# Loading the Q/K projection panels with one transfer on SyncE's queue instead of two halves on SyncE's and ScalarE's

## The chip, the cores and the metric

One Trainium2 chip, all 8 NeuronCores, one batch element on each core; the cores exchange nothing. The metric is the device time of the slowest core in microseconds. In the profile PE is TensorE, DVE is VectorE, ACT is ScalarE, POOL is GpSimd, SP is SyncE. All data are float32.

## What is computed

A transformer block on x of shape (8, 4096, 1024): a causal single-head attention with a query width of 64, then a feed-forward layer with weights that are fake-quantized to 8 bits and a rank-16 addition.

```python
def reference(x, Wq, Wk, Wv, W_fc, b_fc, A_fc, B_fc, W_proj, b_proj, A_proj, B_proj):
    x = x + attn(_layernorm(x), Wq, Wk, Wv)
    x = x + ffn(_layernorm(x), W_fc, b_fc, A_fc, B_fc, W_proj, b_proj, A_proj, B_proj)
    return x

def attn(X, Wq, Wk, Wv):
    Q = X @ Wq
    K = X @ Wk
    V = X @ Wv
    scores = jnp.einsum('btd,bsd->bts', Q, K)
    scores = jnp.where(causal[None, :, :], scores, -jnp.inf)
    return jax.nn.softmax(scores / math.sqrt(64), axis=2) @ V

def ffn(h, ...):
    h = qat_lora_linear(h, W_fc, b_fc, A_fc, B_fc)
    h = jax.nn.gelu(h, approximate=False)
    return qat_lora_linear(h, W_proj, b_proj, A_proj, B_proj)
```

`qat_lora_linear` multiplies by the weight rounded to 255 levels of its largest magnitude, and adds the bias and 2 * (x A^T) B^T.

## The kernel before

Each core works on 4096 rows of 1024 numbers. A small scheduler (`Prog.emit`) writes one instruction list for each engine, in the order in which the program emits; engines and DMA queues run their lists strictly in order, and a wait is placed where a buffer (`Buf`) has an earlier writer or reader. A DMA stands in the list of the engine that issues it: `dma("sync", ...)` on SP, `dma("scalar", ...)` on ACT between ACT's own activations, `dma("gpsimd", ...)` on POOL.

The program has three parts. In the first, two generators alternate (L447 to L455): three steps of `gen_prep`, then one of `gen_p1ab`. `gen_prep` (L266) prepares the feed-forward weights, first w1 (W_fc), then w2 (W_proj): it loads 512 KB pieces over ACT's queue to find the maximum, then loads each piece again, rounds it on DVE (L321, L324, L327), transposes it on PE in eight chunks with the low-rank addition, evicts each chunk on ACT (L338) and stores it over POOL. Each of these later steps issues two loads on ACT's queue, behind the evictions of the step before: 8 KB of bfcB or bprB, and 512 KB of wfc or wpr.

`gen_p1ab` (L387) first takes 32 tiles of x, one a step: layernorm, eight transposes into A4, the product with Wv, and for every second tile a store of the transposed 256 rows, 128 x 2048, to the scratch tensor yt. After that it goes over 16 panels p of yt, one a step (L425 to L445). A panel is loaded back into A4 (p even) or A5 (p odd), and 16 calls of `mm` with 256 columns, eight with the chunks of Wq (`swq`) and eight with those of Wk (`swk`), form Q and K of the panel. Each call stands in the trace as two matmuls, so that a panel is 16 matmuls `ps<-A,swq` and 16 `ps<-A,swk`. DVE copies the results to AW (L442). The loads of panels 0 to 11 stand among the last quantizing steps of w2; panels 12 to 15 follow each other with nothing between.

The panel load consists of two DMAs of 512 KB: columns 0 to 1023 over SP's queue, columns 1024 to 2047 over ACT's. A4 is tracked as four buffers and A5 as two, and each matmul names the one that its chunk c lies in, `bb_[c * nb // 8]`, so that chunks 0 to 3 wait for the SP half and chunks 4 to 7 for the ACT half. A panel's load may start once the matmuls of the panel two before have read the same half of the same buffer.

A barrier ends the first part. The second is attention (32 row tiles, L550 on), the third the feed-forward layer. Neither touches yt.

All matmuls stand on line 212 in the trace, all PE transposes on line 217 and all DMA issues on line 205, since helpers record them; they are told apart by the names of their tiles.

Of the kernel before, what the change touches and what calls it, by code (L numbers as in the profile page):

```python
# [119 lines left out]
def build_program(T):  # L120
# [27 lines left out]
    yt_h = nc.dram_tensor("yt", [T // 256 * 128, 2048], F32, kind="Internal").ap()  # L148
# [44 lines left out]
    bPS = [Buf(f"ps{i}") for i in range(8)]  # L193
# [7 lines left out]
    byt = [Buf(f"yt{i}") for i in range(T // 256)]  # L201
    by2 = [Buf(f"y2_{i}") for i in range(NT)]

    def dma(eng, dst, src, reads, writes, extra=()):
        return P.emit(eng, lambda e, s, _d=dst, _s=src: e.dma_start(out=_d, in_=_s),
                      reads=reads, writes=writes, dma=True, extra=extra)

    def mm(out, lhsT, rhs, start, stop, reads, writes, extra=(), is_tr=None):
        return P.emit("tensor",
                      lambda e, s, _o=out, _l=lhsT, _r=rhs, _st=start, _sp=stop,  # L210
                      _tr=is_tr:
                      e.matmul(_o, _l, _r, start=_st, stop=_sp, is_transpose=_tr),  # L212
                      reads=reads, writes=writes, extra=extra)

    def tr(out, in_, idn, reads, writes, extra=()):
        return P.emit("tensor",
                      lambda e, s, _o=out, _i=in_, _d=idn: e.transpose(_o, _i, _d),  # L217
                      reads=reads, writes=writes, extra=extra)

    def vop(fn, reads, writes, extra=()):  # L220
        return P.emit("vector", fn, reads=reads, writes=writes, extra=extra)
# [131 lines left out]
    def emit_ln(xslot, bslot):  # L353
        vop(lambda e, s, _x=xslot: e.reduce_sum(stc(c_sum), _x, AX.X),
            [bslot], [bST[c_sum]])
        sop(lambda e, s, _x=xslot: e.activation(psum[7][:, 0:512], _x[:, 0:512],
                                                AF.Square, accum_out=stc(c_sq)),
            [bslot], [bPS[7], bST[c_sq]])
        sop(lambda e, s, _x=xslot: e.activation(psum[7][:, 0:512], _x[:, 512:1024],
                                                AF.Square, accum_out=stc(c_tm)),  # L360
            [bslot], [bPS[7], bST[c_tm]])
        vop(lambda e, s: e.tensor_add(stc(c_sq), stc(c_sq), stc(c_tm)),
            [bST[c_sq], bST[c_tm]], [bST[c_sq]])
        vop(lambda e, s: e.tensor_scalar_mul(stc(c_m), stc(c_sum), 1.0 / D),
            [bST[c_sum]], [bST[c_m]])
        vop(lambda e, s: e.tensor_mul(stc(c_tmp), stc(c_m), stc(c_m)),
            [bST[c_m]], [bST[c_tmp]])
        vop(lambda e, s: e.scalar_tensor_tensor(
            stc(c_var), stc(c_sq), 1.0 / D, stc(c_tmp), ALU.mult, ALU.subtract),
            [bST[c_sq], bST[c_tmp]], [bST[c_var]])  # L370
        sop(lambda e, s: e.activation(stc(c_tm), stc(c_var), AF.Sqrt,
                                      bias=stc(c_eps)),
            [bST[c_var], bST[c_eps]], [bST[c_tm]])
        vop(lambda e, s: e.reciprocal(stc(c_r), stc(c_tm)),
            [bST[c_tm]], [bST[c_r]])
        vop(lambda e, s: e.scalar_tensor_tensor(
            stc(c_nmr), stc(c_m), -1.0, stc(c_r), ALU.mult, ALU.mult),
            [bST[c_m], bST[c_r]], [bST[c_nmr]])
        sop(lambda e, s, _x=xslot: e.activation(_x, _x, AF.Identity,  # L379
                                                bias=stc(c_nmr), scale=stc(c_r)),  # L380
            [bST[c_nmr], bST[c_r], bslot], [bslot])
# [5 lines left out]
    def gen_p1ab():  # L387
        wv_src = bass.AP(wv_h.tensor, 0, [[D, 128], [128 * D, ND], [1, D]])
        dma("sync", AW[:], wv_src, [], list(bAW))
        for p in range(NPAN):  # L390
            for tt in range(2):
                t = 2 * p + tt
                xs = A5[:, 1024 * (t % 2):1024 * (t % 2) + 1024]
                bxs = bA5[t % 2]
                dma("sync", xs, x_h[128 * t:128 * t + 128, :], [], [bxs])
                emit_ln(xs, bxs)
                for c in range(ND):
                    tb = c % 2
                    tr(psum[tb][:, 0:128], xs[:, 128 * c:128 * c + 128], ident[:],
                       [bxs, bident], [bPS[tb]])  # L400
                    vop(lambda e, s, _c=c, _tt=tt, _tb=tb: e.tensor_copy(  # L401
                        A4[:, 256 * _c + 128 * _tt:256 * _c + 128 * _tt + 128],
                        psum[_tb][:, 0:128]),
                        [bPS[tb]], [bA4[(256 * c + 128 * tt) // 512]])
                for hh in range(2):
                    vb = 2 + hh
                    for c in range(ND):
                        mm(psum[vb][:, 0:512],
                           A4[:, 256 * c + 128 * tt:256 * c + 128 * tt + 128],
                           AW[:, 1024 * c + 512 * hh:1024 * c + 512 * hh + 512],  # L410
                           c == 0, c == ND - 1,
                           [bA4[(256 * c) // 512],
                            bAW[(1024 * c + 512 * hh) // 512]],
                           [bPS[vb]])
                    vop(lambda e, s, _t=t, _hh=hh, _vb=vb: e.tensor_copy(  # L415
                        A1[:, 1024 * _t + 512 * _hh:1024 * _t + 512 * _hh + 512],
                        psum[_vb][:, 0:512]),
                        [bPS[vb]], [bA1[(1024 * t + 512 * hh) // 512]])
                if tt == 1:
                    dma("gpsimd", yt_h[128 * p:128 * p + 128, :], A4[:],  # L420
                        [bA4[0], bA4[1], bA4[2], bA4[3]], [byt[p]])
                yield
        pnl = [A4, A5]
        bpnl = [[bA4[0], bA4[1], bA4[2], bA4[3]], [bA5[0], bA5[1]]]
        for p in range(NPAN):  # L425
            pb_ = pnl[p % 2]
            bb_ = bpnl[p % 2]
            nb = len(bb_)
            dma("sync", pb_[:, 0:1024], yt_h[128 * p:128 * p + 128, 0:1024],
                [byt[p]], bb_[:nb // 2])  # L430
            dma("scalar", pb_[:, 1024:2048], yt_h[128 * p:128 * p + 128, 1024:2048],
                [byt[p]], bb_[nb // 2:])
            for qk in range(2):
                bank = 2 + qk
                wsb, bwsb = (swq, bswq) if qk == 0 else (swk, bswk)
                dst, bdst = (qT, bqT) if qk == 0 else (kT, bkT)
                for c in range(ND):
                    mm(psum[bank][0:64, 0:256], wsb[:, DQ * c:DQ * c + DQ],
                       pb_[:, 256 * c:256 * c + 256], c == 0, c == ND - 1,
                       [bwsb, bb_[c * nb // 8]], [bPS[bank]])  # L440
                aw_lo = (4096 * qk + 256 * p) // 512
                vop(lambda e, s, _p=p, _d=dst, _b=bank: e.tensor_copy(  # L442
                    _d[:, 256 * _p:256 * _p + 256], psum[_b][0:64, 0:256]),
                    [bPS[bank]], [bdst, bAW[aw_lo]])
            yield  # L445

    _SENT = object()  # L447
    gp, g1 = gen_prep(), gen_p1ab()
    ap_, a1_ = True, True
    while ap_ or a1_:  # L450
# [336 lines left out]
```

How the kernel before makes its waits and increments, by code:

```python
        def run(engobj, sems, _waits=waits, _build=build, _sem=sem, _amt=amt):  # L87
            for s, v in _waits:
                engobj.wait_ge(sems[s], v)
            ins = _build(engobj, sems)
            ins.then_inc(sems[_sem], _amt)
# [21 lines left out]
            def run(engobj, sems, _waits=waits):  # L113
                for s, v in _waits:
                    engobj.wait_ge(sems[s], v)
# [628 lines left out]
            @block.gpsimd  # L744
            def _(eng):
                for run in P.sched["gpsimd"]:
                    run(eng, sems)
                for s, v in final_st:
                    eng.wait_ge(sems[s], v)
```

## Time and profile before

| | us |
|---|---|
| median of the 2 runs | 7514.57 (7450.74 and 7578.40) |
| the profiled execution | 7453.63 |
| span of its slowest core | 7451.8 |
| spans of all cores | 7425.1 to 7451.8 |
| TensorE matmul busy | 6277.8 (84% of the span) |
| VectorE busy | 1089.9 (15%) |
| ScalarE busy | 640.2 (9%) |
| DMA, mean over the span | 91 GB/s |

The profile is that of the slowest core. Times of a view count from the start of the span. A busy time is the sum over instructions, and a wait in the views below is the time that an engine stood still before an instruction, put down to what released it last.

### The profile page before, as it was taken

The page shows a single profiled execution, that of the slowest core. Times are in us where ns is not written, and L with a number is a line of the kernel's source. Part 1 is how long each engine was busy: PE and PEld are TensorE (multiplying, and loading weights), DVE is VectorE, ACT ScalarE, POOL GpSimd, SP SyncE. Part 2 cuts the span into 40 slices and gives each one's busy share as a digit, 9 for nine tenths or more (in the row PEclk, how much of TensorE's full clock was granted, in tenths as well). Part 3 has the DMA queues.
Part 4 walks back from the last instruction along what each step waited for, and adds up shares of the span by engine and source line. Part 5 has one row for each costly group of instructions (what it writes and reads, how often), then busy time and mean ns, then how long its engine had stood idle before and what let it go on. Part 6 is the DMA issues. An engine that isn't in the chain of part 4 may idle for free.

```text
span 7451.8 us, 47796 instructions; the slowest of 8 cores (7425.1 to 7451.8 us)
## 1 busy us (share of the span) xinstructions
PE 6277.8 (84%) x14779; PEld 2843.9 (38%) x14779; DVE 1089.9 (15%) x2747; ACT 640.2 (9%) x1475; POOL 139.5 (2%) x244
## 2 busy tenths in 40 slices
PE   5666666666677888888879999999999999999999
PEld 2233332333333333333334444444444444444444
DVE  3311113211133233232230000000000000000000
ACT  1011110011111111111000011000000000000000
POOL 0000000000000000000000000000000000000000
PEclk8756657755578878888879999999999999999999
DMA  3221122222221000000021111111116555565555
GB/s 108 82 66 57 54 74 85 77 77 72 77 82 48 31 31 26 17 26 17 32 91 43 55 45 43 57 43 49 50 51 202 200 199 205 185 215 199 200 201 179
DMA packets 236566, 679.96 MB, mean 91 GB/s; under 512 B 36273, under 2 KB 102097, under 8 KB 230178
## 3 DMA queue, kind: packets, MB, share of 16 engines
q1 hardware_dynamic: 134786, 281.75, 11.7%
q10 hardware_dynamic: 66976, 210.60, 8.5%
q0 software_dynamic: 34560, 184.56, 6.1%
q8 instruction: 128, 2.10, 0.1%
q14 instruction: 116, 0.95, 0.0%
HBM read 509.04 MB, written 167.77 MB: 91 GB/s over the span
## 4 chain that ended last, share of the span: by engine, by line
PE 78%; DVE 9%; DMA 5%; issue 4%; ACT 3%; DVEq 0%; ACTq 0%; SPq 0%; POOL 0%; POOLq 0%
PE ps L212 75%; PE ps L217 3%; ACT A L546 2%; DMA A<-wpr 1%; DMA A<-w2t 1%; DMA A<-wfc 1%; DVE A L528 1%; DVE stats L281 1%; DVE stats L536 1%; DMA A<-yt 1%; DVE A L324 1%; DVE A L327 1%; DVE A L584 1%; DVE A L321 1%; ACT A L379 1%
## 5 line engine op out<-in xcount | busy, mean ns | idle before, releaser
L212 PE MATMUL ps<-A 128*128 128x512 f32 (+1 forms) x7232 | 3202.6, 590 | 1.9 <-DVE A L564 0.9
L212 PEld LDWEIGHTS ps<-A 128*128 128x128 f32 (+1 forms) x7232 | 1426.0, 211 | 1541.4 <-issue 1539.4
L212 PE MATMUL ps<-A,AW 128*128 128x512 f32 x4096 | 1780.3, 597 | 63.3 <-DMA A<-w2t 26.7
L212 PEld LDWEIGHTS ps<-A,AW 128*128 128x128 f32 x4096 | 781.4, 191 | 1062.0 <-issue 1062.0
L217 PE MATMUL ps<-identt,A 128*128 128x128 f32 (+2 forms) x1105 | 365.7, 360 | 584.8 <-ACT A L379 287.3
L704 DVE TENSOR_TENSOR A<-ps,A 128x512 f32<-128x512 f32 x64 | 44.2, 690 | 3464.4 <-PE ps L212 3461.0
L217 PEld LDWEIGHTS ps<-identt,A 128*128 128x128 f32 (+2 forms) x1105 | 171.2, 162 | 885.3 <-issue 880.4
L212 PE MATMUL ps<-AW,A 128*128 128x512 f32 x1024 | 507.8, 660 | 0.0
L212 PE MATMUL ps<-identt,A 128*128 128x128 f32 x512 | 238.6, 466 | 302.9 <-DVE A L327 302.9
L212 PE MATMUL ps<-AW 64*128 64x512 f32 (+3 forms) x288 | 239.4, 995 | 173.1 <-DVE A L528 147.2
L212 PEld LDWEIGHTS ps<-AW,A 128*128 128x128 f32 x1024 | 219.4, 218 | 269.4 <-issue 269.4
L652 ACT ACTIVATE AW<-ps,sbfc 128x512 f32<-128x512 f32 x256 | 176.1, 688 | 1694.3 <-PE ps L212 1392.2
L564 DVE COPY A<-ps 128x128 f32<-128x128 f32 x528 | 151.2, 291 | 745.4 <-PE ps L217 745.0
L212 PEld LDWEIGHTS ps<-identt,A 128*128 128x128 f32 x512 | 92.0, 180 | 422.3 <-issue 421.2
L338 ACT ACTIVATE A<-ps 128x128 f32<-128x128 f32 x512 | 142.1, 278 | 1215.8 <-PE ps L212 1215.8
L212 PEld LDWEIGHTS ps<-AW 64*128 64x128 f32 x288 | 80.2, 304 | 311.9 <-issue 311.9
L546 ACT ACTIVATE A<-A,stats 128x512 f32<-128x512 f32 (+2 forms) x144 | 111.5, 774 | 226.8 <-DVE stats L541 191.1
L466 ACT ACTIVATE ps<-A 128x512 f32<-128x512 f32 x32 | 19.2, 601 | 1099.1 <-DVE A L584 1099.1
L415 DVE COPY A<-ps 128x512 f32<-128x512 f32 x64 | 44.3, 692 | 467.9 <-PE ps L212 399.9
L212 PE MATMUL ps<-A,swq 128*64 128x256 f32 x256 | 90.3, 519 | 17.7 <-DMA A<-yt 17.7
L401 DVE COPY A<-ps 128x128 f32<-128x128 f32 x256 | 74.7, 292 | 115.8 <-PE ps L217 108.2
L315 DVE TENSOR_SCALAR A<-ps 16x128 f32<-16x128 f32 x64 | 17.6, 275 | 480.4 <-PE ps L217 480.4
(84 smaller groups left out, 1286.9 us busy)
## 6 DMA issues: line engine op xcount, KB each, us to landing
A<-w2t SPq DMA_DIRECT2D x256, 512.0 KB, 5.2
A<-w2t ACTq DMA_DIRECT2D x256, 512.0 KB, 4.4
hT<-AW POOLq DMA_DIRECT2D x32, 2048.0 KB, 7.1
AW<-hT SPq DMA_DIRECT2D x512, 128.0 KB, 3.5
A<-wfc ACTq DMA_DIRECT2D x64, 512.0 KB, 4.2
A<-x SPq DMA_DIRECT2D x64, 512.0 KB, 3.3
A<-wpr ACTq DMA_DIRECT2D x64, 512.0 KB, 4.7
y<-A POOLq DMA_DIRECT2D x64, 512.0 KB, 2.9
```

The source lines that it names most:

```text
L212: e.matmul(_o, _l, _r, start=_st, stop=_sp, is_transpose=_tr),
L217: lambda e, s, _o=out, _i=in_, _d=idn: e.transpose(_o, _i, _d),
L281: vop(lambda e, s, _sl=sl: e.tensor_reduce(stc(c_ptm), _sl, AX.X, ALU.max, apply_absolute_value=True), [bpL[u % 3]], [bST[c_ptm]])
L321: vop(lambda e, s, _sl=sl: e.tensor_single_scalar(pqa, _sl, stc(c_wsi), ALU.mult), [bpL[u % 3], bST[c_wsi]], [bpqa])
L324: vop(lambda e, s: e.tensor_scalar(pqa, pqa, stc(c_cg), stc(c_cg), ALU.add, ALU.subtract), [bpqa, bST[c_cg]], [bpqa])
L327: vop(lambda e, s, _c=c_ws: e.tensor_single_scalar(pqa, pqa, stc(_c), ALU.mult), [bpqa, bST[c_ws]], [bpqa])
L338: sop(lambda e, s, _cc=cc, _tb=tb: e.activation(pstage[:, 128 * _cc:128 * _cc + 128], psum[_tb][:, 0:128], AF.Identity), [bPS[tb]], [bpstage])
L379: sop(lambda e, s, _x=xslot: e.activation(_x, _x, AF.Identity, bias=stc(c_nmr), scale=stc(c_r)), [bST[c_nmr], bST[c_r], bslot], [bslot])
L401: vop(lambda e, s, _c=c, _tt=tt, _tb=tb: e.tensor_copy(A4[:, 256 * _c + 128 * _tt:256 * _c + 128 * _tt + 128], psum[_tb][:, 0:128]), [bPS[ ...
L546: sop(lambda e, s, _kt=kt, _w=w, _a=acc: e.activation(Pbuf[:, 512 * _kt:512 * _kt + _w], Pbuf[:, 512 * _kt:512 * _kt + _w], AF.Exp, bias=s ...
L564: vop(lambda e, s, _kc=kc, _tb=tb: e.tensor_copy(A7[:, 128 * (_kc % 4):128 * (_kc % 4) + 128], psum[_tb][:, 0:128]), [bPS[tb]], [bA7[kc % 4]])
L652: sop(lambda e, s, _fc=fc, _p=p, _hb=hb: e.activation(hbuf[:, 512 * _p:512 * _p + 512], psum[_hb][:, 0:512], AF.Gelu, bias=sbfc[:, _fc:_fc ...
```

## The change

Each panel is loaded by one DMA of 1 MB on SP's queue. The matmuls of the panel name all buffers of the panel as read, not only the one in which their chunk lies.

```diff
@@ -425,11 +425,7 @@
         for p in range(NPAN):
             pb_ = pnl[p % 2]
             bb_ = bpnl[p % 2]
-            nb = len(bb_)
-            dma("sync", pb_[:, 0:1024], yt_h[128 * p:128 * p + 128, 0:1024],
-                [byt[p]], bb_[:nb // 2])
-            dma("scalar", pb_[:, 1024:2048], yt_h[128 * p:128 * p + 128, 1024:2048],
-                [byt[p]], bb_[nb // 2:])
+            dma("sync", pb_[:], yt_h[128 * p:128 * p + 128, :], [byt[p]], bb_)
             for qk in range(2):
                 bank = 2 + qk
                 wsb, bwsb = (swq, bswq) if qk == 0 else (swk, bswk)
@@ -437,7 +433,7 @@
                 for c in range(ND):
                     mm(psum[bank][0:64, 0:256], wsb[:, DQ * c:DQ * c + DQ],
                        pb_[:, 256 * c:256 * c + 256], c == 0, c == ND - 1,
-                       [bwsb, bb_[c * nb // 8]], [bPS[bank]])
+                       [bwsb] + bb_, [bPS[bank]])
                 aw_lo = (4096 * qk + 256 * p) // 512
                 vop(lambda e, s, _p=p, _d=dst, _b=bank: e.tensor_copy(
                     _d[:, 256 * _p:256 * _p + 256], psum[_b][0:64, 0:256]),
```

## Rows read from the trace of the kernel before

**Rows 1.** Span and mean granted TensorE clock of the slowest core, from the cores.

```profile
core 0: 7451.8 us, clock 0.855
```

**Rows 2.** Stretches: length, busy PE PEld DVE ACT POOL (count), PEclk, DMA share, GB/s.

```profile
1419.00:2080.00 661.00, 444.97 (x1316) 257.46 (x1317) 96.78 (x167) 71.06 (x256) 28.38 (x32) 0.60 0.24 75
2080.00:7451.00 5371.00, 4930.89 (x11380) 2152.52 (x11380) 641.66 (x1770) 402.75 (x770) 85.28 (x160) 0.93 0.28 97
```

**Rows 3.** Waits of TensorE, 1410 to 2080: us in total, times, longest.

```profile
PE ps L217 <- DMA A<-bprB: 41.3, 20, 2.6
PE ps L212 <- DMA A<-yt: 17.7, 12, 2.3
```

**Rows 4.** The chain that ended last, panels 10 and 11: start, us, what.

```profile
2016.60 5.05 DMA A<-yt
...
2041.25 4.13 DMA A<-yt
```

**Rows 5.** Timeline of TensorE, panel 0, then panel 3: start, us, instructions, [wait before].

```profile
1434.86 3.67 PE L212 MATMUL ps<-A,swq 128*64 128x256 f32 x8
1440.26 3.65 PE L212 MATMUL ps<-A,swq 128*64 128x256 f32 x8 [1.72 <-DMA A<-yt]
1443.69 3.92 PE L212 MATMUL ps<-A,swk 128*64 128x256 f32 x16
...
1615.51 1.91 PE L212 MATMUL ps<-A,swq 128*64 128x256 f32 x8 [0.84 <-DMA A<-yt]
```

**Rows 6.** Timeline and one stretch (columns as rows 2) at the start of panel 10.

```profile
2016.07 3.25 PE L212 MATMUL ps<-A,swq 128*64 128x256 f32 x7
2016.58 0.28 ACT L338 ACTIVATE A<-ps 128x128 f32<-128x128 f32 x1 [1.14 <-PE ps L212]
2016.60 0.33 ACTq L205 DMA_DIRECT2D A<-yt  x1
2017.07 0.34 ACTq L205 DMA_DIRECT2D A<-bprB  x1
...
2016.00:2018.00 2.00, 2.00 (x6) 1.15 (x6) 0.00 (x0) 0.28 (x1) 0.55 (x1) 0.50 0.12 41
```

**Rows 7.** Timeline of TensorE in panels 12 to 14, and panel 12's stretch.

```profile
2050.71 3.62 PE L212 MATMUL ps<-A,swq 128*64 128x256 f32 x16
2054.17 3.62 PE L212 MATMUL ps<-A,swk 128*64 128x256 f32 x16
...
2064.53 1.67 PE L212 MATMUL ps<-A,swq 128*64 128x256 f32 x7
...
2050.71:2057.62 6.91, 6.91 (x34) 1.00 0.46 151
```

**Rows 8.** Panels 0 to 11 as stretches: us, PE busy, PEclk, DMA share, GB/s.

```profile
1494.31:1505.88 11.57, 10.68 (x33) 0.65 0.46 144
...
1610.99:1620.81 9.82, 8.98 (x34) 0.80 0.53 174
...
1784.53:1798.18 13.65, 11.89 (x33) 0.58 0.41 124
...
sum 136.22, PE 118.52; mean PE 9.88
```

**Rows 9.** ACT's panel loads issued from 2051 to 2058: duration ns, first and last start.

```profile
L205 ACTq DMA_DIRECT2D A<-yt x2: 326/326/326, 2051.0 to 2057.9; - x2
```

**Rows 10.** DMA issues of the whole span: count, KB each, median us from issue to landing.

```profile
A<-wpr ACTq DMA_DIRECT2D x64, 512.0 KB, 4.7
...
yt<-A POOLq DMA_DIRECT2D x16, 1024.0 KB, 5.9
...
A<-yt SPq DMA_DIRECT2D x16, 512.0 KB, 3.7
A<-yt ACTq DMA_DIRECT2D x16, 512.0 KB, 4.7
AW<-wv SPq DMA_DIRECT2D x1, 4096.0 KB, 23.1
```

## The prediction

> **What bounds the kernel now.** I read the cores first: the profiled execution took 7453.6 us, of which 7451.8 are the span of the slowest core, so 1.8 us lie around it [rows 1]. Three stretches divide that core; the last two are shown [rows 2]. Up to 1419 the layernorm and the V product run, from 1419 to 2080 the stretch that the edit touches, and the last 5371 us (attention and the feed-forward layer) keep TensorE busy for 4931 us at a granted clock of 0.93. The edited code does nothing outside the second stretch, which is 661 us, 9% of the span. Two per cent of the time, about what a measurement of this kernel can tell from no change, is 149 us. The reader can see already that the edit would have to move more than a fifth of its own stretch to be seen.
>
> Inside the stretch the waits of TensorE come next [rows 3]. It stands 41.3 us on the small bprB load of the quantizing steps, and 17.7 us, 12 times, on the panel load that is edited. The chain of waits runs through that load: at 2016.60 5.05 us of it and at 2041.25 4.13 us, each handing over to matmuls [rows 4]. So the wait is on the path that sets the end, and not beside it.
>
> The timeline shows how it arises [rows 5]. Panel 0 starts its matmuls at 1434.86, because the first half came early over SP's queue: eight matmuls, then 1.72 us of waiting for the second half. ACT issues that second half only after its last eviction (L338); in panel 10 the eviction begins at 2016.58, half a microsecond after the panel's matmuls began at 2016.07, and the issue follows directly [rows 6]. The load then takes 4 to 5 us while half a panel of work is 3.4 us. Twelve panels (0 to 11) stand among quantizing steps that way; the last four follow each other directly, at 6.91 us each, with no wait [rows 7]. (Matmuls are counted here as the trace has them, 32 to a panel, the first eight on SP's half.)
>
> **The change, part by part.** *The ACT half moves to SP.* In the quantizing panels SP has only these loads to issue. Its wait is for the matmuls of the panel two before: panel 1 ends at 1505.88, and panel 3, which uses the same buffer, starts at 1610.99 [rows 8]. The load has 105 us; whatever 1 MB takes, it is there. The 12 waits should go. Their full size is more than the 17.7 us: on the low clock eight matmuls count 3.67 us from first start to last end, but from start to start 3.43 us (1440.26 to 1443.69 [rows 5]), so each wait breaks the row of matmuls by its own length and 0.24 us more: 17.7 + 12 x 0.24 = 20.6 us.
>
> *The clock.* A break of the matmuls is not worth its length alone. At 1440.26 eight matmuls take 3.43 us (0.429 us each), and in the tail sixteen take 3.46 us (2054.17 minus 2050.71, 0.216 us each, granted clock 1.00 [rows 5, 7]): the two levels, 1.2 and 2.4 GHz. A panel entirely on the high level is 6.91 us, on the low level 32 x 0.429 = 13.7 us. The twelve panels together take 136.2 us [rows 8]. Of that 12 x 6.91 = 82.9 us is work on the high level and 20.6 us are the breaks; the remaining 32.7 us are what the low level costs, half of the time spent on it, which is therefore 65 us, 5.4 us a panel. The panels differ: panel 3 (9.82 us) runs only its first eight on the low level, panel 6 (13.65 us, mean clock 0.58) almost everything [rows 5, 8]. What happens to this term when the break goes is not shown by the trace, so I bound it. If the clock rises at the same moment after the panel's start as before, the matmuls that fill the break run on the low level and give back half of it: 10.3 us are gained. If every panel rose as early as panel 3 (9.82 - 6.91 - 1.1 for its break = 1.8 us lost to the low level), twelve panels would take 12 x 8.7 = 104 us: 32 us gained. I take the value between, the low-level time unchanged, which gives the 20.6 us themselves; it is nearest to the rows, since six panels have a mean clock of 0.79 or more, panel 3 with 0.80 among them, and argue for the gain at the early end, and six have 0.76 or less, panels 1 and 6 among them, and argue for the late end [rows 8].
>
> The Trainium skill bears on this term ("TensorE: Matmul & The Clock Gate", Part 1: The HAM clock gate): the slow clock is the default, sustained activity releases it, and idling throttles it again. By that rule a panel without a break would leave the low level sooner than before, and the sum would go to the bound of 32 us, 7422 us in all, where the value that I take gives 7433. The trace bears it out for the six panels like panel 3 and not for the six like panel 6.
>
> *One DMA of 1 MB in place of two of 0.5 MB.* In the quantizing panels its length is hidden as above. The cover is gone only in the tail, panels 13 to 15, whose load can go out when the panel two before has finished. Before, ACT's half went out at 2057.9 for panel 14, whose first matmul is at 2064.53 [rows 7, 9], so 6.6 us ahead, and SP's half had gone out before that. Now the whole load waits for the last reader and goes out at about 2057.9. What 1 MB on one queue takes is not shown for a load; the nearest rows are 3.7 us for 0.5 MB on SP, 5.9 us for a 1 MB store (yt from POOL), and 23.1 us for the 4 MB of wv, 5.8 us for each MB [rows 10]. I take 5.8: it lands 0.8 us before its use, cost nothing. The lower bound is 3.7 us, also nothing; the upper bound, twice the ACT half's 4.7 us, is 9.4 us, 2.8 us late, three times: 8.4 us.
>
> *The coarse dependency.* The first matmul of a panel now waits for all of it, not the first half. In the quantizing panels all of it is there long before; in the tail this is the same 0.8 us of room. Behind a late panel TensorE holds everything else in order; nothing else is queued on SP but the next panel, the mask and x.
>
> *Issue slots.* ACT loses 16 issues of 0.33 us. In panel 10 bprB follows at 2017.07 [rows 6], and wpr after it; they leave some 0.4 us earlier. Both are needed only after the panel's matmuls, 10 to 14 us on, and wpr takes 4.7 us [rows 10], so nothing is gained. Without the panel as cover a step waits for them about 2 us (bprB 41.3 us in 20 waits [rows 3]), but those steps are not touched.
>
> **Sum.** 12 breaks -20.6 us, low clock 0 (between +10.3 and -11.4), tail 0 (up to +8.4), issue slots 0. 7453.6 - 20.6 = 7433 us, 0.3% faster. The lower of the two runs shown (7450.7) stands 3 us under the profiled execution, the higher (7578.4) 125 us above it, for which this profile has no row; the forecast is for a run like the profiled one.
>
> **Rivals.**
> 1. *Half of the gain:* the clock rises at the same moment as before. For it: six panels stay low until well after the break. 7453.6 - 10.3 = 7443 us.
> 2. *The clock rises sooner:* each panel loses to the low level only what panel 3 does. For it: the six panels like panel 3; against it: the quantizing transposes before a panel are continuous too and stay low (clock 0.50 in panel 10's first 2 us [rows 6]). 7453.6 - 32 = 7422 us. By the rule of the Trainium skill quoted above ("TensorE: Matmul & The Clock Gate", Part 1) this would be the likelier case.
> 3. *The clock stays low through the panel,* the case on the other side: without the break TensorE would go through all 32 matmuls at 0.429 us, 12 x 13.7 = 164 us in place of 136, so 7482 us. It decides from the point where the low-level time of a panel passes 5.4 + 2 x 20.6 / 12 = 8.8 us on average. For it: panel 6 spent about 9.5 us there (13.65 - 6.91 - a break of about 2 us, doubled); against it: panels 1 and 3, of 11.57 and 9.82 us, rose sooner [rows 8].
> 4. *The tail stalls on the one queue:* at 9.4 us a load gives back 8.4 us, 7441 us. It would cancel the gain only at 6.6 + 20.6 / 3 = 13.5 us for 1 MB, more than twice what the wv load shows for each MB.
> 5. *Nothing moves,* because SP's load still lands late: 7454 us. Against it: 105 us of room.
>
> **How the numbers follow.** Chances: forecast 0.60 (own range 7427 to 7439), rival 1 0.15, rival 2 0.15, rival 3 0.04, rival 4 0.04, rival 5 0.02. The range starts at rival 2 less a few us of scatter between executions, 7415. At its top it passes rival 3 (7482) and takes in a median of which half is a run like the higher one: 7443 + 128 / 2 = 7507, since the two runs shown lie 128 us apart. None of these cases moves 149 us. The whole cost of breaks and low clock in the edited panels is 136.2 - 82.9 = 53 us, the most that could be won; a loss of 149 us would need each of the 16 panels to take 9 us more. Hence faster by over 2% 0.01, within 2% 0.98, slower by over 2% 0.01.
>
> **What would show it.** Right: TensorE's 12 waits on the panel load are gone; the panel's 32 matmuls stand in one piece; the twelve panels sum to about 116 us; the loads go out on SP as soon as the panel two before has ended; the last four panels stay at 6.91 us; the other two stretches keep their 1419 and 5371 us. Wrong: a wait on the panel load in the tail (rival 4), twelve panels at 126 us or more with a late rise of the clock (rivals 1 and 3), or a difference in the last stretch, to which I give no cause.

## The result, and the profile after

| | before | changed |
|---|---|---|
| median of all runs, us | 8115.44 (7450.74 to 8491.98, 11 runs) | 7907.05 (7405.36 to 8395.46, 13 runs) |
| profiled execution, us | 7453.63 | 7411.08 |
| span of its slowest core | 7451.8 | 7407.4 |
| mean span of its eight cores | 7437.8 | 7395.9 |

In many executions of any version the cores of one die or of both show a lower granted clock and the time grows by up to 14%, so the two medians cannot be read against each other, and the ratio and all comparisons below use only the executions, or the cores, without it. That ratio is 0.9946, with an interval of 0.993 to 0.9962: 0.54% faster, about 40 us, and by the bound of 2% no change that counts.

Three stretches of the slowest cores, core 0 before and core 5 of the changed kernel, cut at the first panel's first matmul and at the issue of the attention's mask. The columns are length, PE busy (instructions), PEclk, DMA share, GB/s. Before:

```profile
0.00:1434.86 1434.86, 911.84 (x2112) 0.69 0.22 75
1434.86:2079.85 644.99, 434.97 (x1288) 0.60 0.25 77
2079.85:7451.80 5371.95, 4931.01 (x11380) 0.93 0.28 97
```

Changed:

```profile
0.00:1437.05 1437.05, 912.19 (x2113) 0.69 0.23 76
1437.05:2042.66 605.61, 413.87 (x1288) 0.62 0.25 80
2042.66:7407.40 5364.74, 4925.43 (x11380) 0.93 0.28 97
```

The middle stretch lost 39 us with the same 1288 matmuls in it. The other two differ by 2 and 7 us; over the eight cores of each execution the last stretch lies between 5355 and 5373 us before and between 5349 and 5368 us after, so its mean difference of 2.9 us is inside what the cores differ among themselves.

The waits of TensorE there, changed kernel, 1410 to 2044 (total us, times, longest), to be held against [rows 3]:

```profile
PE ps L217 <- DMA A<-bprB: 42.3, 20, 2.7
PE ps L217 <- DVE stats L284: 2.3, 1, 2.3
PE ps L212 <- issue: 1.6, 1, 1.6
```

The row for the panel load is gone. Panel 3 in TensorE's timeline, against [rows 5], stands in one piece, sixteen matmuls with Wq and sixteen with Wk:

```profile
1602.98 5.03 PE L212 MATMUL ps<-A,swq 128*64 128x256 f32 x16
1607.84 3.62 PE L212 MATMUL ps<-A,swk 128*64 128x256 f32 x16
1611.39 0.28 PE L217 MATMUL ps<-identt,A 128*16 128x128 f32 x1
```

Panels 0 to 11 as stretches (length, PE busy, PEclk, DMA share, GB/s), against [rows 8]:

```profile
1437.05:1446.49 9.44, 9.44 (x33) 0.74 0.37 112
...
1602.98:1611.39 8.41, 8.41 (x33) 0.83 0.42 126
...
1820.31:1829.28 8.97, 8.97 (x34) 0.78 0.39 120
...
sum 105.33, PE 105.33; mean PE 8.78
```

Their sum went from 136.2 to 105.3 us. PE busy equals the length in each, so nothing is left to wait for, and the mean clock of a panel is 0.74 to 0.83 where it was 0.58 to 0.85. That is 31 of the 39 us. The other 8 us are in the quantizing steps between the panels, whose own instructions and loads the edit does not touch. The first of the three steps behind a panel became shorter: here from 2 us to 6 us after panel 8 ended, before and then changed.

```profile
1914.18:1916.18 2.00, 0.30 (x1) 0.79 0.00 0
1916.18:1918.18 2.00, 2.00 (x7) 0.50 0.00 0
```

```profile
1886.08:1888.08 2.00, 0.29 (x2) 1.00 0.97 406
1888.08:1890.08 2.00, 2.00 (x9) 0.75 0.16 57
```

Before, the clock had fallen to its low level when the step's transposes began, 3.7 us after the panel; now it is still on the high level, and in the second window nine matmuls run in place of seven.

In the tail the single load does what was estimated. The three loads issued from 2012 to 2030, us from issue to landing:

```profile
L205 SPq DMA_DIRECT2D A<-yt x3: 319/320/320, 2013.8 to 2027.6; - x3
...
DMA to landing us min/median/max: 5.1/5.6/6.0
```

### The profile page after: what moved, and what is told of

Its sections match the earlier page's. It is cut to its first block, busy times and chain, and to the rows that moved or that the text cites. A ratio compares the mean times of both kernels' runs of the same rounds, so it can differ in the third digit from the quotient of the medians.

```text
span 7407.4 us, 47743 instructions; the slowest of 8 cores (7379.1 to 7407.4 us)
## 1 busy us (share of the span) xinstructions
PE 6251.5 (84%) x14779; PEld 2836.3 (38%) x14779; DVE 1087.4 (15%) x2747; ACT 639.9 (9%) x1475; POOL 139.5 (2%) x244
## 4 chain that ended last, share of the span: by engine, by line
PE 79%; DVE 9%; DMA 5%; issue 4%; ACT 3%; DVEq 0%; ACTq 0%; SPq 0%; POOL 0%; POOLq 0%
PE ps L212 76%; PE ps L217 3%; ACT A L542 2%; DMA A<-wpr 1%; DMA A<-wfc 1%; DMA A<-w2t 1%; DVE A L524 1%; DVE stats L281 1%; DVE stats L532 1%; DVE A L324 1%; DVE A L327 1%; DVE A L580 1%; DVE A L321 1%; ACT A L379 1%; DVE A L629 0%
## 5 line engine op out<-in xcount | busy, mean ns | idle before, releaser
L560 DVE COPY A<-ps 128x128 f32<-128x128 f32 x528 | 151.3, 291 | 745.9 <-PE ps L217 745.7
L401 DVE COPY A<-ps 128x128 f32<-128x128 f32 x256 | 74.7, 292 | 115.9 <-PE ps L217 108.9
L629 DVE COPY A<-ps 128x128 f32<-128x128 f32 x256 | 65.0, 290 | 119.9 <-PE ps L217 119.6
```

Source lines behind the costliest of these rows:

```text
L401: vop(lambda e, s, _c=c, _tt=tt, _tb=tb: e.tensor_copy(A4[:, 256 * _c + 128 * _tt:256 * _c + 128 * _tt + 128], psum[_tb][:, 0:128]), [bPS[ ...
L560: vop(lambda e, s, _kc=kc, _tb=tb: e.tensor_copy(A7[:, 128 * (_kc % 4):128 * (_kc % 4) + 128], psum[_tb][:, 0:128]), [bPS[tb]], [bA7[kc % 4]])
```

## The experiments

Theory 1: the second half, issued on ACT behind the evictions of the step before, breaks the row of matmuls in twelve panels; the break costs its own length and sets back the moment at which the clock rises, in the panel and behind it. Rival A: the form of the load counts, one transfer and one wait. Rival B: ACT's freed queue and the emptier DMA engines give the 8 us between the panels. Rival C: the new period of a panel and its three steps, 55.0 us from start to start where it was 58.1, happens to fit some rhythm of the clock.

All numbers of the table are read from TensorE's timeline: the stretch from panel 0's first matmul to the first matmul of attention, cut into panels and the steps between them, as means over as many cores as the second column counts. The last column is the time that TensorE stands before panels 1 to 11, and panels 11 to 15 are taken with what follows them up to attention. Cores of one kernel lie within 1 to 10 us of each other, most within 6, so a few us can be told apart here where the whole time cannot.

| kernel | cores | stretch | panels 0 to 10 | panels 11 to 15 | steps between | waits before panels 1 to 11 |
|---|---|---|---|---|---|---|
| before | 8 | 646.2 | 125.6 | 40.6 | 480.0 | 0 |
| changed | 8 | 608.0 | 98.2 | 38.3 | 471.5 | 0 |
| e1, two halves on SP | 4 | 608.7 | 99.1 | 38.2 | 471.4 | 0 |
| e5, halves one panel ahead | 6 | 610.3 | 101.8 | 38.0 | 470.5 | 0 |
| e4, changed with another load on ACT | 8 | 612.4 | 97.8 | 41.3 | 473.3 | 0 |
| e2, coarse waits only | 6 | 675.4 | 103.6 | 38.3 | 478.9 | 54.6 |
| e3, one load on ACT | 6 | 681.2 | 101.6 | 39.9 | 475.0 | 64.7 |
| e6s, short break by VectorE | 6 | 621.0 | 106.3 | 38.8 | 475.9 | 0 |
| e6l, long break by VectorE | 6 | 648.2 | 125.5 | 41.2 | 481.4 | 0 |
| e7r, delay between panels | 8 | 645.8 | 103.8 | 39.3 | 502.7 | 0 |
| e7x, long delay between panels | 6 | 660.8 | 102.2 | 38.2 | 520.5 | 0 |
| e8, all preparation loads on SP | 4 | 552.1 | 99.8 | 38.2 | 414.2 | 0 |
| e9, e8 with two stage buffers | 6 | 538.4 | 103.5 | 38.2 | 396.7 | 0 |

**Which part of the change does it.** The queue alone, without merging and without the coarse waits:

```diff
-            dma("scalar", pb_[:, 1024:2048], yt_h[...],
+            dma("sync", pb_[:, 1024:2048], yt_h[...],
                 [byt[p]], bb_[nb // 2:])
```

> The kernel before, but the second half of each panel is issued on SP too: two DMAs of 512 KB, each half with its own wait, as before. Theory 1 (the late half on ACT's queue breaks the panel, and the break sets the rise of the clock back): like the changed kernel, ratio to before about 0.9946, no wait of TensorE on the panel load, panels 0 to 11 together about 105 us. Rival A (the single 1 MB transfer and the single wait are what counts): no better than 0.998, panels near 136 us.

Measured: stretch 608.7 us, no wait on the panel load. That is the changed kernel within 1 us. Moving the second half is the whole effect that can be seen; one transfer or two makes no difference beyond that.

The coarse waits alone, loads as before:

```diff
-                       [bwsb, bb_[c * nb // 8]], [bPS[bank]])
+                       [bwsb] + bb_, [bPS[bank]])
```

> The kernel before with one part of the change: every matmul of a panel names all of the panel's buffers, while the loads stay in two halves on SP and ACT. TensorE then stands before the panel, not in it. Theory 1: a wait of about 5.3 us before each of 12 panels, but the 32 matmuls in one piece, 8.8 us a panel as in the changed kernel; panel and wait about 14.1 us where before has 11.35 us, so +33 us, and the steps between the panels give back up to 8 us: slower by 25 to 33 us, ratio 1.0035 to 1.0045. Without an effect of the break on the clock the 32 matmuls would keep their 9.6 us (11.35 less a break of 1.7 us): slower by some 43 us, ratio 1.006. Rival A (coarse waits help): 0.998 or less.

Measured: the stretch is 29 us longer than before, and 34 us with the wait of some 5 us ahead of panel 0, which lies just outside it; theory 1 had given 25 to 33 us for all. TensorE's waits (core 5), panel 1, and the time from 2 us to 6 us behind that panel:

```profile
PE ps L212 <- DMA A<-yt: 54.8, 12, 5.1
```

```profile
1499.87 6.03 PE L212 MATMUL ps<-A,swq 128*64 128x256 f32 x16 [5.13 <-DMA A<-yt]
1505.74 3.62 PE L212 MATMUL ps<-A,swk 128*64 128x256 f32 x16
1509.28 0.28 PE L217 MATMUL ps<-identt,A 128*16 128x128 f32 x1
```

```profile
1511.28:1513.28 2.00, 0.52 (x2) 0.57 0.47 174
1513.28:1515.28 2.00, 2.00 (x6) 0.50 0.00 0
```

The wait has moved in front of the panel, and the panel is 9.4 us, less than the 9.6 us that the matmuls of before take without their break, more than the 8.8 us that I gave; this run does not tell the two well apart. The steps gave back 1 us, not up to 8. By the clock records of the six cores, the clock rises 4.9 us after the first matmul of such a panel on the mean (3.9 us in the changed kernel) and falls 3.3 us behind its end (4.6 us), while the transposes of the next step begin some 3.5 us behind it: in 41 of 60 gaps they find the low level at once, although no panel is broken. So a late load of 5 us in front costs more than a break of 1.7 us inside, although it leaves the panel whole.

The merged load and the coarse waits, but on ACT:

```diff
-            dma("sync", pb_[:], yt_h[128 * p:128 * p + 128, :], [byt[p]], bb_)
+            dma("scalar", pb_[:], yt_h[128 * p:128 * p + 128, :], [byt[p]], bb_)
```

> The changed kernel with its one 1 MB load on ACT's queue, where the second half was: merged, coarse waits, but not moved to SP. Theory 1: TensorE waits 6 to 8 us before each of panels 0 to 11, then 32 matmuls in one piece of 8.8 us; slower than before by 30 to 60 us. In the tail the last four panels keep 6.91 us, since 1 MB lands in under 6.6 us. Rival A (one transfer is what counts): faster than before by 20 us or more.

Measured: the stretch is 35 us longer than before, with 65 us of waits in it, and 41 us longer with the wait ahead of panel 0. Together with e1 this ends rival A.

Both halves on their old queues, issued one panel earlier (of the edit, the calls that replace the two loads):

```diff
+            if p == 0:
+                load_panel(0)
+            if p + 1 < NPAN:
+                load_panel(p + 1)
```

> The kernel before with both halves on their old queues, SP and ACT, but each panel's loads are emitted one panel step earlier, right after the matmuls of the panel before it. Theory 1 (what counts is that the second half stands behind the evictions of the step just before its use, not on which queue it is): as the changed kernel, 0.9946, panels about 105 us, no wait. If it is the queue itself (ACT busy with DMA issues): 0.997 or more.

Measured: stretch 610.3 us. A single wait on the load is left on each core, 1.7 us on core 4, in panel 0, whose second half cannot go ahead; the other panels are as short as in the changed kernel. ACT's queue is no obstacle by itself; what hurt was the place in it.

**Is it ACT's queue or the DMA engines that gave the 8 us between the panels?** The changed kernel with a 512 KB load at the old place on ACT, into a part of AW that nobody reads:

```diff
+            q = 2048 * (p % 4)
+            dma("scalar", AW[64:128, q:q + 2048], yt_h[128 * p:128 * p + 64, :],
+                [byt[p]], [bdum[p % 4]], extra=vrd)
```

> The changed kernel with an additional 512 KB load for each panel on ACT's queue, at the place where before had the second half; it goes to a part of AW that nobody reads, and nobody waits for it. It gives ACT's queue and the DMA engines their old load back. Theory 1: nothing changes against the changed kernel, ratio to before 0.9946 within 0.001, the steps between the panels stay at about 471 us. Rival B (what is won between the panels, about 8 us, comes from ACT's freed queue: bprB and wpr 0.4 us earlier, fewer transfers at once): the steps go back to about 480 us, ratio 0.9957.

Measured: the steps take 473.3 us, not 480. Rival B falls. What the steps take goes with the clock instead. By the clock records, TensorE works behind each panel, before the clock falls, for 0.5 us at the high level in the kernel before and for 1.5 us in the changed one; in e4 it is 1.3 us, in e3 1.2, in e6s (below) 1.0, in e2 0.7 and in e6l (below) 0.4 us, and the steps between of the table stand in the same order.

The 4 us on the whole stretch are mostly in panels 11 to 15 (41.3 against 38.3 us): with another load beside it the panel load of the tail comes late once, by 2.6 us on core 5. So the tail's room, estimated at 0.8 us, was not enough for a second load beside the first.

**Does a break alone do it, without any DMA?** In the changed kernel the matmul of chunk 4 is made to wait for a chain of n small VectorE instructions (128x1), which itself waits for chunk 3:

```diff
+                    if qk == 0 and c == 4 and p < 12:
+                        chain(n, [bPS[bank]])
+                        brk = [bST[22]]
```

With n = 1:

> The changed kernel with an artificial break in panels 0 to 11 at the place of the old one: the matmul of chunk 4 waits for one small VectorE instruction (128x1) that itself waits for chunk 3. The break should be about 0.7 us, no DMA in it. Theory 1 (a break of the matmuls costs itself and sets the clock's rise back): if a short break is enough to set the clock back, each panel takes 8.8 + 0.7 us and up to 1.7 us more, 12 panels 114 to 134 us; if it is too short for that, 114 us. Rival (a break costs only itself; the low clock before came from something else): 114 us here and, in the run with the long break, about 129 us.

Measured: waits of 0.41 us (4.9 us in 12). Panels 0 to 10 take 8.1 us more than in the changed kernel; with 0.24 us each for the restart the breaks themselves are 11 x 0.65 = 7.2 us. So in the panels the short break costs itself and hardly more. The steps got 4 us longer, so that the whole stretch grew by 13.0 us, more than the 7.8 us of its twelve breaks.

With n = 6:

> The same with a chain of six small VectorE instructions, a break of about 2 us without any DMA, like the longest of before. Theory 1: panels back to 11.3 us or more, 12 together 135 to 145 us, with the rise of the clock at 5 to 11 us after the panel's start, and the steps between the panels back toward 480 us; ratio to before about 1.000. Rival (a break costs only itself): 105 + 12 x 2 = 129 us, the steps at 471 us, ratio 0.998.

Measured: the kernel of before is back, without its late load: stretch 648.2 us against 646.2, panels 0 to 10 125.5 against 125.6, steps 481.4 against 480.0. TensorE's waits (core 0), panel 1, and panels 0 to 10 as stretches, three of them shown:

```profile
PE ps L212 <- DVE stats L427: 20.9, 12, 1.9
```

```profile
1495.62 3.67 PE L212 MATMUL ps<-A,swq 128*64 128x256 f32 x8
1501.01 3.65 PE L212 MATMUL ps<-A,swq 128*64 128x256 f32 x8 [1.71 <-DVE stats L427]
1504.45 4.89 PE L212 MATMUL ps<-A,swk 128*64 128x256 f32 x16
```

```profile
1495.62:1509.26 13.64, 11.93 (x33) 0.58 0.25 79
1555.29:1565.66 10.37, 8.66 (x33) 0.86 0.32 102
...
1962.97:1976.85 13.88, 11.97 (x33) 0.58 0.25 77
...
sum 131.48, PE 112.26; mean PE 10.21
```

The same break gives both kinds of panel that before had. Some rise to the high level around the break (10.4 us), others only after further matmuls on the low level (13.6 to 13.9 us). Of the 72 panels 0 to 11 of the six cores, 45 take 10.3 to 10.9 us, about an unbroken panel and the break, and 27 take 12.0 to 13.9 us; core 3 has two of the long kind, core 0 six. What decides between the two kinds is not shown. Against the changed kernel the stretch is 40.2 us longer, while the breaks are 20.9 + 12 x 0.24 = 23.8 us: the other 16 us are the clock, 6 in the panels and 10 in the steps. On the mean a break costs more than itself, and this is the cause, shown by itself.

**Or is the new period lucky?** The same chain of six behind panels 0 to 10, before the next step, so that the period grows and no panel is broken:

```diff
+            if p < 11:
+                chain(6, [])
             yield
```

> The changed kernel with the same chain of six small VectorE instructions behind each of the panels 0 to 10, before the next quantizing step. It lengthens the period of panels from 54.5 to about 56.2 us as the long break does, but breaks no panel. Theory 1: panels keep 8.4 to 9.4 us each, 105 to 113 us together, the steps between get 11 x 1.7 = 18 us longer; ratio to before about 0.997. Rival C (the panels of the changed kernel are short because their period of 54.5 us happens to fit the clock's own rhythm): panels spread over 9 to 13 us as before, 125 us or more together, ratio 0.9995 or more.

Measured: panels 0 to 10 take 106 to 110 us, from which nothing is drawn, for the reason that the next expectation gives. The same kernel again:

> The kernel of the earlier run with a chain of six small VectorE instructions behind panels 0 to 10, once more, because its profiled execution had every core below the full high level of the clock. From the panel's first matmul to the end of panel 15 the changed kernel has 608 us. Theory 1: panels 0 to 10 together 98 to 102 us, as in the changed kernel, and the steps between 471 plus 11 times 1.2 to 2.2 us, 484 to 495 us; in all 621 to 635 us. Rival C (the period of 54.5 us fits the clock's rhythm by luck): panels 0 to 10 back to 122 us or more. Between the two, 104 to 110 us, a part of the short panels is luck: some 6 to 10 us.

Measured: stretch 645.8 us, more than I gave. Panels as stretches (core 3), then its timeline behind panel 1:

```profile
1485.91:1495.71 9.80, 9.80 (x33) 0.71 0.34 108
...
1660.72:1670.16 9.44, 9.44 (x34) 0.74 0.37 112
...
sum 106.49, PE 106.49; mean PE 9.68
```

```profile
1495.71 0.28 PE L217 MATMUL ps<-identt,A 128*16 128x128 f32 x1
...
1496.23 1.43 DVE L427 TENSOR_SCALAR stats<-stats 128x1 f32<-128x1 f32 x6
...
1500.60 0.45 PE L212 MATMUL ps<-identt,A 128*128 128x128 f32 x1 [4.61 <-DVE A L327]
1500.97 0.79 PE L212 MATMUL ps<-A 16*128 16x128 f32 x2
```

No unbroken panel is above 10.01 us on this core. The period came out at 58.3 us from panel start to panel start, practically that of before, 58.1 us, with panels of 11.4 us there. So rival C does not explain the long panels of before. But two things depend on when work falls. The panels are 0.5 us longer on the mean (103.8 against 98.2 us for eleven). And the steps grew by 31 us where the chain is 11 x 1.43 = 16 us: the transposes start 4.9 us after the panel in place of 3.5 us (0.45 and 0.79 us for them at once, the low level), so what the first step had won is gone, about 1 us each. On cores 0, 2 and 5 the steps are another 10 us longer than on cores 3, 4 and 7; on core 2 a wait on bprB of 4.07 us stands where others have 2 us. Why is open.

With a chain of 14:

```diff
-                chain(6, [])
+                chain(14, [])
```

> The same with 14 small VectorE instructions, about 3.4 us, for another period again, about 57.5 us, near the 58 us of before. Theory 1: panels 0 to 10 together 98 to 102 us. Rival C: 122 us or more, as before with the same period. If part of it is luck: 104 to 110 us. The steps between get 11 times 3.2 to 4.2 us longer: 506 to 518 us.

Measured: panels 0 to 10 102.2 us with the long delay; the steps take 520.5 us, 49 us more than in the changed kernel, a little above the 506 to 518 us given. The period is now 59.8 us, and the panels stay 23 us under those of before. Rival C is left with 4 to 6 us of the eleven panels, and which of the two readings they belong to stays open.

**Does the same cure work elsewhere?** All loads of the weight preparation stand on ACT's queue behind the evictions of the step before. Changed kernel, with every `dma("scalar", ...)` of `gen_prep` issued on SP:

```diff
-                dma("scalar", sl, w_h[128 * t:128 * t + 128,
+                dma("sync", sl, w_h[128 * t:128 * t + 128,
...
-                    dma("scalar", rs, b_h[128 * t:128 * t + 128, :], [], [bpraw[u % 2]])
+                    dma("sync", rs, b_h[128 * t:128 * t + 128, :], [], [bpraw[u % 2]])
```

> The changed kernel, with the loads of the weight preparation (the pieces of wfc and wpr, bfcB, bprB, the low-rank factors) moved from ACT's queue to SP's as well. They stand behind ACT's evictions of the step before, as the panel's second half did. Theory 1 applied to them: the waits on bfcB, bprB, wfc and wpr (about 44 + 41 + 45 + 50 us in the trace of before) go, 180 us less, and the clock gains a little: ratio to before 0.965 to 0.975. Rival (SP's queue, now in order with the x tiles and the panels, makes them as late as before, or VectorE takes over as the bound): 0.99 or more.

Measured: on twelve cores of three executions 7285 us on the mean, on twelve of the kernel before, run beside it, 7447 us: 0.978, 162 us less, and some 110 us below the mean span of the changed kernel. That is less than the 180 us given, because not every wait vanished and a new one arose. Among the waits of core 4, 0 to 1910:

```profile
ACT A L338 <- DMA w1t<-A: 125.5, 21, 6.2
ACT A L338 <- DMA w2t<-A: 109.0, 18, 10.2
PE ps L212 <- ACT A L338: 45.4, 34, 5.2
DVE A L321 <- DMA A<-wpr: 5.4, 2, 2.9
PE ps L217 <- DMA A<-bprB: 5.0, 2, 2.6
```

The load waits (bprB 41.3 us [rows 3]) are down to some 5 us each, and a new one is there: ACT waits for POOL's store of the piece before, since there is one stage buffer, and TensorE waits for ACT. On top of that, a second stage buffer, at the price of the third load buffer (the lines that use them are left out):

```diff
-    pL = [A2[:, 0:1024], A2[:, 1024:2048], A2[:, 5248:6272]]
+    pL = [A2[:, 0:1024], A2[:, 1024:2048]]
-    pstage = A2[:, 3072:4096]
+    pstages = [A2[:, 3072:4096], A2[:, 5248:6272]]
```

> The changed kernel with all loads of the weight preparation on SP's queue, and a second stage buffer for the transposed piece, so that ACT's evictions need not wait for POOL's store of the piece before (a wait of 45 us in the run with the loads on SP); the third load buffer is given up for it. Theory 1 applied further: the first matmul of panel 0 some 90 us earlier than before, the stretch from there to the end of panel 15 about 540 us in place of 646; on cores that run undisturbed 190 to 205 us faster than before, ratio 0.973 to 0.975. If the two load buffers are too few, the load waits come back and it is no better than 160 us.

Measured: the stretch is 538.4 us, as given, but the time is not better than with e8: 7279 us on eight cores against 7434 us of the kernel before, run beside it, about 155 us less, where 190 to 205 had been given. Two waits of core 4 show where the gain went:

```profile
PE ps L217 <- ACT A L380: 335.4, 32, 34.1
ACT ps L357 <- DMA A<-x: 519.9, 20, 28.4
```

Ahead of panel 0 TensorE waits for the layernorm of the x tiles (L380 here, L379 with e8, where it was 278.7 us), which share ACT and DVE with the quantizing steps. And the layernorm now stands still for its x tile, 519.9 us on ACT in 20 waits, where it was 40.6 us in 18 with e8. The x loads are in SP's list among the weight pieces, which have two buffers here in place of three. So a load is late there again, as the second case of the expectation had it; how much of TensorE's additional 57 us it makes was not tested.

## Why the prediction was wrong

- **The bound, and the place** were right. Only the middle stretch changed, the 12 waits went, and nothing beyond 2% moved.
- **The breaks, -20.6 us,** were right. The eight cores of before have 18.0 us of waits on the mean, with the restarts 20.9 us, and all of it went, in the changed kernel as in e1.
- **The clock in the panels, taken as 0,** is the first step that failed. I had bounded it between +10.3 and -11.4 us and took the middle, because the panels of before were split six to six. It measured -8.8 us: the panels together lost 29.7 us on the mean of eight cores, of which 20.9 are breaks. On the two slowest cores the low level costs 105.3 - 82.9 = 22.4 us in place of 32.7 us, 3.7 us a panel on it in place of 5.4, and the twelve panels sum to 105.3 us where about 116 was to be seen. This is rival 2 (panels 32 us shorter; 30.9 us on those two cores). The even split was not evidence for the middle: a late rise and a break stood in the same panels, and e6l shows that the break makes late risers, 27 of 72 panels there. All twelve unbroken panels on core 5 rise within their first sixteen matmuls, since the second sixteen take 3.62 us in each. The rule of the Trainium skill that stood beside this term ("TensorE: Matmul & The Clock Gate", Part 1: The HAM clock gate) says that activity releases the slow clock and idling brings it back. On these twelve panels the trace agrees with it further than I let it.
- **The first step behind each panel, not in the sum at all,** is the second. I said that steps outside the panels are not touched. Their loads and instructions are not, but the clock that they find is. It was worth 8.5 us over eleven gaps, e6l took it away again without touching a step, e2, whose whole panels rise later, kept 1 us of it, and in e7r a delay of the step lost it.
- **The tail** was right: 1 MB lands in 5.1 to 6.0 us where 5.8 was taken, and the last panels stay at 6.91 us.
- **The issue slots,** costed at nothing, were right (e4).
- **The number.** -20.9, -8.8 and -8.5 make -38.2 us of the stretch; the mean span of eight cores fell by 41.9 us. The remaining 3.7 us lie in stretches whose cores differ by more. With the two terms 7433 would have been 7415; the profiled execution at 7411.1 lies just below the range's lower end of 7415, which I had set a few us under rival 2 without the steps. The upper end, 7507, had foreseen one run like the higher of two, not a median of thirteen at 7907 us.

## What to carry to other kernels

A load that an engine issues between its own compute starts only when that engine gets there: look in the timeline at what precedes the issue, and move the issue to an idle queue or one step ahead (e1 and e5 gave 609 and 610 us, the changed kernel 608). When a stall sits inside a burst of matmuls that starts on the low clock, price it on the mean at more than its length, and ask what runs right after the burst, which finds the clock that the burst leaves. Where a term has known bounds, decide by what makes the difference between the rows, not by their count: a delay of the same size put there by another engine, as in e6l, tells what a break is worth.

## What the runs showed of the hardware that was not expected

- A break of 1.74 us in the middle of 32 matmuls, set by VectorE alone, gave panels of 10.3 to 13.9 us where unbroken ones take 8.4 to 10.0 us, while 0.41 us in the same place cost little more than itself in the panel and 4 us in eleven gaps behind it.
- In the step before a panel TensorE works through eight transposes without a gap, about 9 us, and its granted clock is 0.50 when the panel begins; within the panel, unbroken, it rose after 3 to 5 us on core 5.
- A delay of 1.43 us between two bursts that left both whole cost 3.4 us a period (e7r, 37.8 us in eleven), more than twice itself, on some cores for a reason that stays open.
